# Two and three of four row tiles scattered in the attention stage, and the remaining gathers dealt out over its steps

**Trace summary.** The page is one execution under the profiler, slowest core; times in us unless marked ns, Lnnn a source line. Parts: engine busy times, 40 slices in busy tenths (PEclk is TensorE's granted clock), DMA queues, the critical chain, the costliest instruction groups (busy, mean ns, idle before and its releaser), DMA issues.

```text
span 3747.1 us, 58511 instructions
## 1 busy us (share of the span) xinstructions
PE 2790.9 (74%) x16380; PEld 1812.0 (48%) x16380; DVE 2671.4 (71%) x6911; ACT 2302.0 (61%) x4901; POOL 1906.6 (51%) x1583
## 2 busy tenths in 40 slices
PE   2104999877777777777888788888888878758887
PEld 2003666633334334433444355555555555547776
DVE  3003888677777777777899788777787777756776
ACT  2003999765666665666777665555555555538998
POOL 2772000165676666665400178888888888870000
PEclk9556999988898898988899888887888788879999
DMA  4222666422332233333322255555555565559998
GB/s 144 74 75 96 250 251 251 179 94 96 96 106 96 97 99 96 115 98 95 94 82 84 97 103 116 113 109 114 108 116 111 111 116 108 115 105 416 422 420 359
DMA packets 266477, 546.17 MB, mean 146 GB/s; under 512 B 82628, under 2 KB 159070, under 8 KB 228672
## 3 DMA queue, kind: packets, MB, share of 16 engines
q1 hardware_dynamic: 172287, 447.60, 35.0%
q0 software_dynamic: 94080, 97.34, 13.9%
HBM read 317.77 MB, written 235.91 MB: 148 GB/s over the span
## 4 chain that ended last, share of the span: by engine, by line
issue 23%; PE 18%; ACT 16%; POOL 13%; DVE 12%; another core or an unknown queue 10%; DMA 5%; SPq 1%; POOLq 0%; DVEq 0%; ACTq 0%
POOL sum_dram L588 7%; POOL x_dram L576 6%; ACT d_n L990 5%; PE bank L1177 3%; PE bank L1359 3%; ACT a_nd L1009 2%; PE bank L1256 2%; PE bank L1261 2%; ACT a_ns L1009 2%; PE bank L1211 2%; DVE f_ssp_out L941 2%; DMA sum_dram<-b_sum,b_at 2%; ACT turned L987 1%; ACT f_ln_out L1162 1%
## 5 line engine op out<-in xcount | busy, mean ns | idle before, releaser
L588 POOL DMA_INDIRECT sum_dram<-b_sum,b_at x392 | 646.8, 1650 | 136.6 <-issue 109.4
L541 POOL DMA_INDIRECT a_xs<-in_x,index x392 | 391.7, 999 | 599.6 <-ACT a_ns L1009 416.9
L546 POOL DMA_INDIRECT a_xd<-in_x,index x392 | 416.4, 1062 | 329.6 <-DVE a_base L810 184.6
L576 POOL DMA_INDIRECT x_dram<-b_xo,sidx x294 | 342.6, 1165 | 103.3 <-issue 92.0
L1211 PE MATMUL bank<-wl,turned 128*128 128x128 f32 x1568 | 237.6, 297 | 157.0 <-issue 74.2
L1328 PE MATMUL bank<-b_rows,b_same 128*128 128x128 bf16 x4704 | 318.9, 232 | 17.6 <-issue 16.6
L712 DVE TENSOR_TENSOR d_x<-bank,d_x 128x512 f32<-128x512 f32 x196 | 133.9, 683 | 272.6 <-remote 198.2
L1328 PEld LDWEIGHTS bank<-b_rows,b_same 128*128 128x128 bf16 x4704 | 297.1, 105 | 24.0 <-issue 23.4
L1211 PEld LDWEIGHTS bank<-wl,turned 128*128 128x128 f32 x1568 | 199.1, 199 | 216.6 <-ACT turned L987 136.1
L987 ACT ACTIVATE turned<-bank 128x512 f32<-128x512 f32 x196 | 115.0, 587 | 281.5 <-remote 237.9
L990 ACT ACTIVATE d_n<-d_x,stat_d_shift,stat_d_rstd 128x128 f32<-128x128 f32 x686 | 284.0, 487 | 0.2 <-DVE stat_d_shift L624 0.2
(11 more groups left out here) (175 smaller groups left out, 7330.1 us busy)
## 6 DMA issues: line engine op xcount, KB each, us to landing
d_x<-in_x SPq DMA_DIRECT2D x49, 1024.0 KB, 6.8
x_dram<-d_x SPq DMA_DIRECT2D x49, 1024.0 KB
d_x<-x_dram SPq DMA_DIRECT2D x49, 1024.0 KB, 11.6
out<-d_x SPq DMA_DIRECT2D x49, 1024.0 KB, 7.7
sum_dram<-zero SPq DMA_DIRECT2D x48, 1024.0 KB
d_n<-sum_dram SPq DMA_DIRECT2D x25, 1024.0 KB, 9.4
x_end_dram<-a_x SPq DMA_DIRECT2D x98, 256.0 KB
b_x<-x_end_dram SPq DMA_DIRECT2D x98, 256.0 KB
```

The lines of the kernel that those rows point to most:

```text
L541: pool.indirect_dma_start(a_xs[i][:, j * F:(j + 1) * F], None, x, column(t, j)).then_inc(gathered[t % GSEM], 16)
L546: pool.indirect_dma_start(a_xd[i][:, j * F:(j + 1) * F], None, x, column(t, TILES + j)).then_inc(gathered[t % GSEM], 16)
L576: pool.indirect_dma_start(x1_dram, bass.IndirectOffsetOnAxis(ap=sidx[s][:, j:j + 1], axis=0), b_xo[s][:, j * F:(j + 1) * F], None, bounds_ ...
L588: pool.indirect_dma_start(sum_dram, bass.IndirectOffsetOnAxis(ap=b_at[s][:, j:j + 1], axis=0), b_sum[s][:, j * F:(j + 1) * F], None, compu ...
```

**Starting point.**

| what | value |
|---|---|
| time, median of 3 runs | 3740.81 us (3729.88 to 3743.56) |
| profiled execution: its own time | 3749.07 us |
| profiled execution: its span | 3747.1 us |
| PE busy | 2790.9 us, 74% |
| DVE (VectorE) busy | 2671.4 us, 71% |
| ACT (ScalarE) busy | 2302.0 us, 61% |
| POOL (GpSimd) busy | 1906.6 us, 51% |
| POOL in the chain of work that ended last | 13% |

**Reference program.**

```python
h = jnp.maximum(_layernorm(x, axis=-1), 0.0)
# 1: attention; s, d are src, dst with one self loop per node
x_l, x_r = h @ W_l + b_l, h @ W_r + b_r           # 4 heads of 32
m = leaky_relu(x_l[s] + x_r[d], 0.2)
e = einsum('ehc,hc->eh', m, att)
alpha = softmax of e over the edges of each d
x = x + segment_sum(alpha * x_l[s], d) + bias
h = jnp.maximum(_layernorm(x, axis=-1), 0.0)
# 2: messages
Wij = (ssp(edge_attr @ Wf1 + bf1) @ Wf2 + bf2) * edge_weight
agg = segment_sum((h @ W_in)[dst] * Wij, src)      # idx_j = dst, idx_i = src
x = x + ssp(agg @ Wo1 + bo1) @ Wo2 + bo2
```

**Modification.** Of each pair of chunks, the even one now has two and the odd one three of its four row tiles scattered in the attention stage, and the message stage scatters the remaining two or one. VectorE's addition ahead of each scatter covers the same tiles. GpSimd issues the scatters of a step first, and behind them one or two sets of four gathers: the 148 sets that are left after the first 24 chunks are dealt out evenly over the 98 steps, with a lower bound that keeps the sets at least some chunks ahead of their use. Seven small setup tiles move to a region that later tiles reuse.

```diff
-EARLY = 1
+EARLY = (2, 3)
...
-        heads = sb("heads", [P, F])
...
+            heads = at("heads", [P, F])
...
-        LATE = 16 * (TILES - EARLY)
+        def early(s):
+            return EARLY[s] * F
+
+        def late(s):
+
+            return 16 * (TILES - EARLY[1 - s])
...
-                    sp.wait_ge(x1_scattered[s], LATE * turn(k, u - 2))
+                    sp.wait_ge(x1_scattered[s], late(s) * turn(k, u - 2))
...
-            def gathers(t):
-                i = t % DEPTH
+            def gather_src(t):
                 if t >= GSEM:
                     pool.wait_ge(gathered[t % GSEM], 128 * (t // GSEM))
                     pool.sem_inc(pool_step, 1)
@@ -538,31 +542,43 @@
                     pool.wait_ge(norm_src, t - DEPTH + 1)
                     pool.sem_inc(pool_step, 1)
                 for j in range(TILES):
-                    pool.indirect_dma_start(a_xs[i][:, j * F:(j + 1) * F], None, x, column(t, j)).then_inc(gathered[t % GSEM], 16)
+                    pool.indirect_dma_start(a_xs[t % DEPTH][:, j * F:(j + 1) * F], None, x, column(t, j)).then_inc(gathered[t % GSEM], 16)
+
+            def gather_dst(t):
                 if t >= DEPTH:
+                    pool.wait_ge(norm_dst, t - DEPTH + 1)
+                    pool.sem_inc(pool_step, 1)
                     pool.wait_ge(base_ready, t - DEPTH + 1)
                     pool.sem_inc(pool_step, 1)
                 for j in range(TILES):
-                    pool.indirect_dma_start(a_xd[i][:, j * F:(j + 1) * F], None, x, column(t, TILES + j)).then_inc(gathered[t % GSEM], 16)
+                    pool.indirect_dma_start(a_xd[t % DEPTH][:, j * F:(j + 1) * F], None, x, column(t, TILES + j)).then_inc(gathered[t % GSEM], 16)
+
+            def spread(src, dst, scatter):
+
+                halves = [(f, t) for t in range(DEPTH, NC) for f in (src, dst)]
+                done = 0
+                for t in range(NC):
+                    scatter(t)
+                    until = min(len(halves), max(-(-len(halves) * (t + 1) // NC), 2 * (t + 6 - DEPTH)))
+                    for f, g in halves[done:until]:
+                        f(g)
+                    done = max(done, until)
 
             def early_scatters(t):
                 s = t % 2
                 pool.wait_ge(early_ready, t + 1)
                 pool.sem_inc(pool_step, 1)
-                for j in range(EARLY):
+                for j in range(EARLY[s]):
                     pool.indirect_dma_start(x1_dram, column(t, 2 * TILES + j), a_xo[s][:, j * F:(j + 1) * F], None,
                                             bounds_check=bound, oob_is_err=False).then_inc(early_scattered[s], 16)
 
             for t in range(DEPTH):
-                gathers(t)
+                gather_src(t)
+                gather_dst(t)
             for i in range(RN):
                 pool.wait_ge(x1_stored[i], 16 * in_slot[i])
                 pool.sem_inc(pool_step, 1)
-            for t in range(NC + 2):
-                if t + DEPTH < NC:
-                    gathers(t + DEPTH)
-                if t >= 2:
-                    early_scatters(t - 2)
+            spread(gather_src, gather_dst, early_scatters)
...
```

The remaining lines of the diff put the new counts in place of the old ones in the waits and slices of the message stage and of VectorE:

```diff
-                for j in range(EARLY, TILES):
+                for j in range(EARLY[1 - s], TILES):
-                        dve.wait_ge(early_scattered[s], 16 * EARLY * ((t - 4) // 2 + 1))
-                    dve.tensor_tensor(a_xo[s][:, 0:EARLY * F], a_x1[s][:, 0:EARLY * F], bo_row[:, 0:EARLY * F], ALU.add).then_inc(early_ready, 1)
+                        dve.wait_ge(early_scattered[s], 16 * EARLY[s] * ((t - 4) // 2 + 1))
+                    dve.tensor_tensor(a_xo[s][:, 0:early(s)], a_x1[s][:, 0:early(s)], bo_row[:, 0:early(s)], ALU.add).then_inc(early_ready, 1)
-                dve.wait_ge(early_scattered[s], 16 * EARLY * HALF)
+                dve.wait_ge(early_scattered[s], 16 * EARLY[s] * HALF)
-                    dve.wait_ge(x1_scattered[s], LATE * turn(k, u - 2))
-                dve.tensor_tensor(b_xo[s][:, EARLY * F:], b_x[s][:, EARLY * F:], bo_row[:, EARLY * F:], ALU.add).then_inc(b_xo_ready, 1)
+                    dve.wait_ge(x1_scattered[s], late(s) * turn(k, u - 2))
+                dve.tensor_tensor(b_xo[s][:, early(1 - s):], b_x[s][:, early(1 - s):], bo_row[:, early(1 - s):], ALU.add).then_inc(b_xo_ready, 1)

```

More of the change, by code:

```diff
@@ L109, in gnn @@
         cols = sb("cols", [P, 8])
-        bo1_all = sb("bo1_all", [P, P])
-        bo2_all = sb("bo2_all", [P, F])
         bo_row = sb("bo_row", [P, TILES * F])
[L113 to L116, removed]
         bias3 = sb("bias3", [3, 4, F], BF16)
@@ L193, in gnn @@
             weight_f = at("weight_f", [P, C])
+            rows3 = at("rows3", [3, 3 * F])
+            part3 = at("part3", [3, 3, 2 * F])
+            part3b = at("part3b", [3, 2, 2 * F], BF16)
+            sel3 = at("sel3", [3, 2, 2 * F])
+            bo1_all = at("bo1_all", [P, P])
+            bo2_all = at("bo2_all", [P, F])
+            heads = at("heads", [P, F])
         with ExitStack() as place:
@@ L415, in _ @@
                 sp.wait_ge(end_stored[s], 16 * HALF)
-                sp.wait_ge(early_scattered[s], 16 * EARLY * HALF)
+                sp.wait_ge(early_scattered[s], 16 * EARLY[s] * HALF)
             sp.wait_ge(index_ready, 4)
@@ L466, in _ @@
             for s in range(2):
-                sp.wait_ge(x1_scattered[s], LATE * HALF)
+                sp.wait_ge(x1_scattered[s], late(s) * HALF)
             def load_sums(g, slot):
```

**After the run.** The kernel now needs 2.2% more time.

The changed kernel takes 3816.82 us (median of 10 runs, 3795.18 to 3849.29) where the kernel before takes 3734.24 (10 runs, 3719.70 to 3743.85): a ratio of 1.0218, 95% interval 1.0185 to 1.0252, so about 2.2% slower. The forecast was 3683 us. The profiled execution took 3809.58 us, and its trace shows one stage longer and one shorter. The table goes by the first and the last start of one VectorE instruction of each stage (a_d<-a_max and b_neg, 98 of each, so 97 steps). Its last column counts TensorE's completions in the attention stage: the semaphore updates that the trace has on record (70 to 95% of them), and those of them that came over 1 us after the end of the last matmul that makes them.

What follows compares the result with a forecast made beforehand. GpSimd was taken to set the message stage's pace, with GpSimd, the adds, TensorE and VectorE near 10 us a step after the change. Sum: 3741 - 108 (message stage) + 50 (attention stage), about 3683 us, range 3580 to 3785.

Steps and rivals of the forecast that it cites:

- The gain in the message stage: Message stage: GpSimd's work falls from 12.2 to about 10.0 us a step, the step to about 11.1, saving some 108 us.
- the chain of adds: Message stage: the adds alone can't go faster than 9.75 us a step, 2.60 us of it waiting for the landing.
- The loss in the attention stage: Attention stage: some 18 steps more at the slower pace, about 43 us, plus a wider addition; 50 us counted as lost.
- The even dealing: Attention stage: gathers last until nearly the end, slowing more steps; if it softens the stalls, part comes back, size not given.
- The wider addition on VectorE: Attention stage: perhaps 0.2 us a step more on VectorE, 10 to 20 us.
- The way to the other side: Attention stage: all 98 steps at 14.65 us plus 1.3, costing 150 us; message stage gives 60: 3830 us, chance 0.22.

**Why the prediction was wrong.**

The forecast was 3683 us, a gain of 108 us in the message stage against a loss of 50 in the attention stage. Measured were 3816.82 us, 2.2% slower: in the traced executions 87 us gained against 144 lost.

**The main cause.** In the attention stage TensorE's completions reach the other engines late, by up to 15.6 us, while GpSimd issues a long row of indirect DMAs without a break; then TensorE idles, its granted clock falls to 1.2 GHz (the mean over the stage falls from 0.88 before the change to 0.83 of full speed), and the step ends late. The 147 scatters that the change moves into this stage join those rows. With the scatters moved and the gathers left in their old order, rows of mostly 18 DMAs become rows of mostly 21, the stage takes 1505.7 us instead of 1379.8 and the kernel is 2.1% slower (ratio 1.0207). With the scatters moved, the gathers dealt out, and a wait for landing in each step that breaks the rows, VectorE's waits for TensorE's scores that the profile puts down to no instruction fall from 180.8 to 5.4 us, and the kernel is 0.6% slower instead of 2.2%, although GpSimd issues just as much and waits longer.

**The gain in the message stage** was forecast as GpSimd's work falling from 12.2 to 10.0 us a step, with a step of about 11.1 where three engines meet near 10. The mechanism held and the size was near: the step fell from 12.19 to 11.29 us, 87 us in all. GpSimd now waits 117 us for its own adds to land, which was 5 before, so the chain of adds has become a limit, as the forecast said of it.

**The loss in the attention stage** is the step that failed. The forecast took 14.65 us as the pace of any step with gathers beside it, 12.25 as that of the others, and priced the change as 18 more steps at the slower pace, 43 us; the 147 scatters themselves had no price in its sum. But the pace with gathers isn't fixed, and the scatters have a price: with the gathers dealt out evenly, the stage takes 1327.5 us with one tile of a chunk scattered and 1523.5 us with two and three, 2.0 us a step more. By the starts of the scan of the maxima, VectorE's long instruction at the head of each step, before the change the first 74 steps took 14.98 us and the last 24 took 11.91; after it they take 15.55 and 16.17. That is 73 x 0.57 = 42 us and 24 x 4.26 = 102 us, together the 144. The 102 us fit the rows: the last 24 steps had no gathers and no late completion before and now have rows of mostly 21 DMAs, with 49 of 145 recorded completions over 1 us late. The 42 us don't follow from the length of the rows, which is 17 where it was 18; what makes them stays open, and executions of the changed kernel are themselves up to 54 us apart. The stalls were in the trace before (108.6 us of such waits); what made them wasn't asked.

**The even dealing** was named as the cost, since it spreads gathers over more steps; that it might soften the stalls was mentioned and hardly counted. It is a small gain by itself: with the gathers dealt out and one tile scattered early as before, the kernel took 3689.12 us, ratio 0.9895 (0.9821 to 0.9969). Its rows are mostly of 14 DMAs instead of 18, and 156 of 610 recorded completions were over 1 us late instead of 187 of 656.

**The wider addition on VectorE**, 10 to 20 us in the forecast, adds 21 us of busy time and no visible time to a step: with the rows of x loaded by SyncE instead of gathered by GpSimd, the attention stage runs with the wide addition at 11.93 us a step, against 11.91 in the last 24 steps before the change.

**The way to the other side** was named: all 98 steps at the slow pace and worse by a scatter, 150 us lost and 60 gained, 3830 us. It came near, with 144 and 87, but partly by luck: by its own paces, 98 steps at 14.65 + 1.3 us against 74 at 14.65 and 24 at 12.25, it should have counted some 185 us lost. Its 1.3 us a step is of the size of the 1.7 to 2.0 us that 1.5 more scatters cost in the two orders of the gathers, but it gave no reason why a step should take up the time of a scatter; many of the late completions come only when a row of DMAs is over, which would be one, but it wasn't tried by itself. It had a chance of 0.22, because the slow pace was read as belonging to the gathers and not as something that further work on GpSimd makes worse.

What stays open is by which path a row of GpSimd's DMAs holds TensorE's completions, and whether GpSimd's unbroken issuing does it or the unbroken presence of its DMAs in flight: the wait for landing broke both. The amount of traffic isn't it: with SyncE's loads the same buffers take more bytes a second and no completion is late. The random order of the rows isn't enough: with the rows broken up the order is the same. Nor is the length of a row enough: in the message stage of the kernel before GpSimd issues up to 252 DMAs without a break, from looped code and without gathers, and there 52 of 591 recorded completions are over 1 us late and none over 3.4; whether the loop or the missing gathers make the difference wasn't tried. The Trainium skill says in "SBUF — State Buffer", section "Who interferes with whom", that TensorE and ScalarE never wait on anyone for SBUF and that DMA contends with no engine; the runs here don't contradict it, since the work seems to be done in time, but a kernel's engines do wait. In the Trainium skill's "TensorE: Matmul & The Clock Gate", section "HAM oscillation — how this bites in real kernels", it says that TensorE is throttled anew when a wait leaves it idle; the trace agrees, with 0.99 granted before such a wait and 0.50 in it.

**What to carry to other kernels.**

Work that moves off one stage's limit isn't free in another because the engine is idle half the time there: ask what its instructions do to the others while it is busy, and how long it stays busy without a break. A wait without a known releaser that comes and goes with one engine's activity is a cost of that activity; price further work on that engine by it, not by the engine's own free time. In this kernel indirect DMAs by GpSimd beside a tight TensorE chain cost less in short rows with pauses (0.6% slower instead of 2.2%), and loads by SyncE cost nothing that shows (11.93 us a step, against 11.91 without gathers before the change).

**What the runs showed of the hardware.**

All of it is for the attention stage of these kernels, by the recorded semaphore updates; a row is here a run of GpSimd's indirect DMAs of 128 rows of 512 B (0.95 to 1.9 us each) that begin less than 2 us after the end of the one before.

- In rows of 13 or more DMAs TensorE's completions came up to 16.2 us late, in rows of 9 to 12 up to 4.9 us, in rows of up to 7 never by 1 us. In the kernel before and after, none of those over 1 us late was due in the first 8 us of a row, and the last of them came 3.2 us after a row's end.
- Only TensorE is touched: the recorded updates by VectorE and ScalarE came within 0.02 us of their end.
- 2.5 scatters a step without gathers by GpSimd cost no visible time: 11.93 us a step, against 11.91 with one.
- When GpSimd waits for a gather's landing in the attention stage, it stands idle for 2.6 to 3.7 us in the rows shown.
